# Expert results added into the output tensor itself, empty rows bounded away, the last two tiles turned on TensorE, the first tile loaded from two queues

## The chip, the cores and the metric

One Trainium2 chip, one core. The metric is the device time of one execution in microseconds. Three runs of the kernel before gave 749.35 us as their median (748.01 to 750.9).

## The reference

A transformer block over B = 8 sequences of T = 257 tokens (256 and a class token) with C = 256 channels: a token mixer with a masked weight bias, a delta-rule attention, and a mixture of experts with E = 8 experts of width FF = 512, of which each token takes the best two. Only the last part is touched by the change:

```
scores = x @ Wg.T ; topk_scores, topk_idx = top_k(scores, 2) ; p = softmax(topk_scores)
expert_out[e] = (silu(x @ W1[e].T) * (x @ W2[e].T)) @ W3[e].T
h = h + sum over the two chosen e of p_e * expert_out[e]          # x is the layer norm of h
```

The 8 x 257 x 2 = 4112 (token, expert) pairs of these inputs fall on the eight experts as 477, 728, 365, 440, 386, 513, 558 and 645 (counted from the reference's scores).

## The kernel before, in words

The program is written by hand for six engines with semaphores; the order of work on each engine is the order of its code. SP issues most plain DMAs, ACT the loads of the expert tiles, POOL (GpSimd) the indirect ones.

The experts' part works on NT = 40 tiles of 128 rows, the largest number that can be needed. Each normalised token row is scattered by POOL (34 indirect DMAs, L795) to a DRAM table `expert_in`, in the region of its expert, with two more columns: the token's number times two, and the first of its experts. SP writes 128 zero rows behind the last row of each region (L660). `start`, `row_i` and `etab` say for each tile at which row it begins and which expert it has. The inputs fill 4 + 6 + 3 + 4 + 4 + 5 + 5 + 6 = 37 tiles, eight of them partly; tiles 37, 38 and 39 hold only rows of the zero kind. A row of this kind carries a token number behind the last token, so its result goes to spare rows.

For tile n, the engines do this:

- ACT reads `row_i[n]` into a register and issues four loads of 32 partitions and one of the two extra columns (`load_tile`, L1106 to L1112). DVE turns the rows by blocks (`rows_turned`, L1667), TensorE multiplies by W1 and W2 (L2073, 8 matrix instructions in all), ACT takes Silu (L1117), DVE the product into `hid` (`gated`, L1677).
- The hidden rows are turned through DRAM: DVE turns blocks (L1682), SP stores them to `hid_rows` (L671) and loads them back in four pieces (L676), ACT puts these in order (`side_by_side`, L1121). TensorE then multiplies by W3 (`down`, L2089), two tiles behind the W1 and W2 products, and ACT scales by the gate (`result`, L1132). The last tile alone is turned by TensorE (`turn_hidden`, L2080) and copied by ACT (`transposed_hidden`, L1126).
- DVE works out where the tile's rows and gates lie (`pairs_of`, L1655 to L1662). POOL gathers the gates from the DRAM table `gates` (`gate_in`, L805), and adds the tile's result to the DRAM table `acc` with an indirect accumulating DMA (`results_out`, L816). Each add waits until the add before it has landed, since two rows of one token may be in flight. So the adds are a chain of their own.

Around this, SP stores `h` to `acc` before the experts begin (L652, one DMA in which each partition is one run of 16 KB, and L653), then zeros to its spare rows (L655, L656), then the zero rows of the eight regions (L660), then waits for the scatters and stores `gate` to `gates` (L666, 128 runs of 136 bytes). When all adds have landed, it copies `acc` to `out` (L697, eight DMAs, and L699) and waits for them. In `acc` and `gates`, token (b, t) has row p x 17 + n by partition p and column n of `h`.

The engines' programs for tiles 4 to 35 are loops; tiles 0 to 3 and 36 to 39 are written out.

Of the kernel before, what the change touches and what calls it, by code (L numbers as in the profile page):

```python
# [127 lines left out]
def vit_block(nc, x_ch, x_tok, cls_tok, tWq, tWk, tWv, tbq, tbk, tbv, w_bias, mask, out_w, out_b, ln_g, ln_b,  # L128
              aWq, aWk, aWv, aWb, aWo, conv_q, conv_k, conv_v, o_norm, Wg, W1, W2, W3, out):
    with ExitStack() as ctx:  # L130
# [13 lines left out]
        acc = nc.dram_tensor("acc", [P * NTILE + P, C], F32).ap()  # L144
        gates = nc.dram_tensor("gates", [TOPK * (P * NTILE + P), 1], F32).ap()
# [395 lines left out]
        def _(sp):  # L541
# [109 lines left out]
            by_row = acc[0:P * NTILE, :].rearrange("(p n) c -> p n c", n=NTILE)  # L651
# [4 lines left out]
            sp.dma_start(gates[TOPK * P * NTILE:, :].rearrange("(p r) o -> p (r o)", p=P), zero_rows[:, 0:TOPK]).then_inc(gates_stored, 16)  # L656
            sp.wait_ge(zslot_ready, 1)
            for e in range(E):
# [45 lines left out]
        def _(pool):  # L704
# [19 lines left out]
            st.link(nc.gpsimd.iota(token2[:, :], pattern=[[TOPK, NTILE]], base=0, channel_multiplier=TOPK * NTILE,  # L724
# [62 lines left out]
            nc.gpsimd.iota(zero_rows[:, C:C + 1], pattern=[[0, 1]], base=TOPK * P * NTILE, channel_multiplier=TOPK,  # L787
# [32 lines left out]
            pool.wait_ge(gates_stored, 32)  # L820
            for n in range(3):
                gate_in(tile(n))
            pool.wait_ge(acc_stored, 48)
# [15 lines left out]
        def _(act):  # L839
# [266 lines left out]
            def load_tile(j):  # L1106
                row = act.value_load(row_i[0:1, ds(j.n, 1)], min_val=0, max_val=E * REGION - P)
                for q in range(4):
# [15 lines left out]
            def transposed_hidden(j):  # L1124
                act.wait_ge(ht_ready, 1)
                nc.scalar.copy(hidT[:, j.slot, :], ps[:, 5, :]).then_inc(hidT_ready, 1)  # L1126
# [17 lines left out]
            act.wait_ge(etab_ready, 1)  # L1144
            act.wait_ge(zeroed, 16 * E)
            act.wait_ge(scattered, 16 * TOPK * NTILE)
            for n in range(3):
                ge(act, xsT_ready, n - 1)
                load_tile(tile(n))
# [16 lines left out]
        def _(dve):  # L1166
# [517 lines left out]
            def step(j, coming):  # L1684
                if coming is None:
                    pairs_of(j)
                    gated(j, True)
# [473 lines left out]
```

## Time and profile before

| | us |
|---|---|
| median of three runs (lowest, highest) | 749.35 (748.01, 750.9) |
| the profiled execution | 748.77 |
| its span in the profile | 747.0 |
| busy in the span: TensorE | 548.0 |
| busy in the span: VectorE (DVE) | 460.0 |
| busy in the span: ScalarE (ACT) | 300.2 |
| busy in the span: GpSimd (POOL) | 206.8 |

The span runs from the first to the last instruction of the profiled execution; 1.77 us of its time lie outside. Busy time is that of compute instructions and, on POOL, of indirect DMAs while their descriptors are made. All times below are counted from the start of the span. Lines of the profile are those of the kernel before. "SPq" and "ACTq" are DMA-issuing instructions on SP and ACT.

### The profile page before, as it was taken

The page shows a single profiled execution, that of the slowest core. Times are in us where ns is not written, and L with a number is a line of the kernel's source. Part 1 is how long each engine was busy: PE and PEld are TensorE (multiplying, and loading weights), DVE is VectorE, ACT ScalarE, POOL GpSimd, SP SyncE. Part 2 cuts the span into 40 slices and gives each one's busy share as a digit, 9 for nine tenths or more (in the row PEclk, how much of TensorE's full clock was granted, in tenths as well). Part 3 has the DMA queues.
Part 4 walks back from the last instruction along what each step waited for, and adds up shares of the span by engine and source line. Part 5 has one row for each costly group of instructions (what it writes and reads, how often), then busy time and mean ns, then how long its engine had stood idle before and what let it go on. Part 6 is the DMA issues. An engine that isn't in the chain of part 4 may idle for free.

```text
span 747.0 us, 17161 instructions
## 1 busy us (share of the span) xinstructions
PE 548.0 (73%) x6048; PEld 385.9 (52%) x6049; DVE 460.0 (62%) x1168; ACT 300.2 (40%) x657; POOL 206.8 (28%) x218
## 2 busy tenths in 40 slices
PE   2787888986799420357687868706999999999971
PEld 1565656654498310246566756602655565565540
DVE  1588989997781999994276977852434343443410
ACT  1126488886563320565384523201222323223220
POOL 2331222220003000000260003761444454544541
PEclk9798999998967575675579989858999999999985
DMA  4210112111138886203303096883666766766635
GB/s 123 57 57 16 44 43 72 50 28 44 48 84 207 222 198 169 87 4 60 76 4 117 5 353 238 313 177 79 141 143 148 154 154 145 164 147 153 153 71 127
DMA packets 111474, 87.31 MB, mean 117 GB/s; under 512 B 40704, under 2 KB 99760, under 8 KB 110896
## 3 DMA queue, kind: packets, MB, share of 16 engines
q1 hardware_dynamic: 72880, 70.54, 32.3%
q0 software_dynamic: 8640, 9.51, 7.6%
q10 hardware_dynamic: 29888, 6.35, 4.8%
q8 instruction: 45, 0.74, 0.4%
q14 instruction: 21, 0.17, 0.1%
HBM read 47.74 MB, written 36.14 MB: 112 GB/s over the span
## 4 chain that ended last, share of the span: by engine, by line
PE 46%; DVE 21%; ACT 8%; DMA 7%; issue 6%; POOL 4%; ACTq 3%; SPq 2%; POOLq 0%; DVEq 0%
PE ps L2073 15%; PE ps L2089 8%; PE ps L1759 4%; DVE arena L1258 4%; DVE arena L1340 4%; POOL expert_in L795 3%; PE ps L1960 2%; ACT arena L503 2%; PE ps L1728 2%; DVE arena L1210 2%; DMA hid_rows<-arena 2%; PE ps L1737 2%; PE ps L1777 2%; ACTq L968 2%; PE ps L1897 2%
## 5 line engine op out<-in xcount | busy, mean ns | idle before, releaser
L2073 PE MATMUL ps<-arena 128*128 x320 | 145.4, 598 | 21.2 <-DVE arena L1667 21.1
L2073 PEld LDWEIGHTS ps<-arena 128*128 128x128 f32 x320 | 61.1, 192 | 82.9 <-issue 81.1
L1677 DVE TENSOR_TENSOR arena<-arena,ps 128x512 f32<-128x512 f32 x40 | 27.5, 687 | 111.8 <-PE ps L2073 93.7
L2089 PE MATMUL ps<-arena 128*128 x320 | 79.1, 392 | 8.2 <-ACT arena L1132 6.3
L816 POOL DMA_INDIRECT acc<-arena,acc_id x40 | 63.3, 1583 | 77.0 <-DMA gate_row<-gates,gate_id 44.4
L1121 ACT COPY arena<-arena 128x512 f32<-128x512 f32 x39 | 24.1, 618 | 145.9 <-DMA arena<-hid_rows 138.4
L2089 PEld LDWEIGHTS ps<-arena 128*128 128x128 f32 x320 | 61.9, 195 | 35.6 <-issue 28.2
L1258 DVE SCALAR_TENSOR_TENSOR arena<-arena,taps 128x257 f32<-128x257 f32 x144 | 64.0, 513 | 8.3 <-ACT arena L867 8.3
L1759 PE MATMUL ps<-arena 128*128 128x257 f32 x192 | 55.4, 435 | 11.7 <-ACT arena L856 5.5
L1897 PE MATMUL ps<-arena 64*32 64x128 f32 (+1 forms) x1088 | 20.3, 283 | 48.1 <-DMA arena<-arena 44.3
L805 POOL DMA_INDIRECT gate_row<-gates,gate_id x40 | 39.1, 978 | 52.4 <-DVE gate_id L1661 42.3
L1759 PEld LDWEIGHTS ps<-arena 128*128 128x128 f32 x192 | 39.1, 213 | 25.1 <-ACT arena L867 9.9
L780 POOL TENSOR_SCALAR arena<-arena,minus 128x256 f32<-128x256 f32 x9 | 8.8, 975 | 140.5 <-PE ps L1926 136.8
L1340 DVE TENSOR_TENSOR arena<-arena 128x480 f32<-128x480 f32 (+28 forms) x62 | 43.3, 742 | 0.3
L1897 PEld LDWEIGHTS ps<-arena 64*32 64x32 f32 x1088 | 16.4, 118 | 51.5 <-DMA arena<-arena 44.5
L795 POOL DMA_INDIRECT expert_in<-arena,slot x34 | 32.9, 967 | 29.4 <-DVE slot L1597 20.3
L1728 PE MATMUL ps<-arena 128*128 128x256 f32 x128 | 32.9, 415 | 10.6 <-POOL arena L755 10.6
L994 ACT ACTIVATE arena<-arena,minus 128x256 f32<-128x256 f32 x50 | 21.7, 509 | 40.1 <-issue 39.2
L1728 PEld LDWEIGHTS ps<-arena 128*128 128x128 f32 x128 | 26.0, 209 | 16.9 <-POOL arena L755 9.2
L865 ACT COPY arena<-ps 128x257 f32<-128x257 f32 x48 | 17.8, 370 | 36.0 <-PE ps L1759 34.8
L503 ACT ACTIVATE arena<-arena,mask 128x512 f32<-128x512 f32 (+1 forms) x49 | 31.8, 736 | 0.0
L755 POOL TENSOR_TENSOR arena<-arena 128x256 f32<-128x256 f32 x16 | 11.8, 755 | 72.0 <-ACT arena L848 72.0
(219 smaller groups left out, 1067.9 us busy)
## 6 DMA issues: line engine op xcount, KB each, us to landing
arena<-in_W SPq DMA_DIRECT2D x24, 512.0 KB, 10.0
hid_rows<-arena SPq DMA_DIRECT2D x39, 256.0 KB, 2.9
arena<-hid_rows SPq DMA_DIRECT2D x156, 64.0 KB
arena<-expert_in ACTq DMA_DIRECT2D x160, 32.0 KB
gram<-arena SPq DMA_DIRECT2D x16, 144.0 KB, 3.8
arena<-gram SPq DMA_DIRECT2D x4, 576.0 KB, 10.0
arena<-arena SPq DMA_DIRECT2D x16, 144.0 KB
v_rows<-h SPq DMA_DIRECT2D x16, 136.0 KB, 10.2
```

The costliest lines, as they stand in the source:

```text
L503: last = masked(out, k, mask8[:, r, 0:1], None, *how) if how else masked(out, k, mask8[:, r, 0:1])
L795: nc.gpsimd.indirect_dma_start(out=expert_in, out_offset=bass.IndirectOffsetOnAxis(ap=slot[0:rows, k, n:n + 1], axis=0), in_=x2[0:rows, n, ...
L805: nc.gpsimd.indirect_dma_start(out=gate_row[:, j.place:j.place + 1], out_offset=None, in_=gates, in_offset=bass.IndirectOffsetOnAxis(ap=ga ...
L816: nc.gpsimd.indirect_dma_start(out=acc, out_offset=bass.IndirectOffsetOnAxis(ap=acc_id[:, j.place:j.place + 1], axis=0), in_=ys[:, j.slot, ...
L1258: last = V.scalar_tensor_tensor(out=c, in0=pre[:, n, k:T + k], scalar=taps[:, n // 2, n % 2, k:k + 1], in1=c, op0=ALU.mult, op1=ALU.add)
L1340: return tmp, V.tensor_tensor(tmp, row.unsqueeze(1).to_broadcast([P, w, m, n]), YT[p][:, 0:w, :, col].unsqueeze(3).to_broadcast([P, w, m, ...
L1677: V.tensor_tensor(o, a, b, ALU.mult).then_inc(hid_ready, 1)
L1728: last = mm(ndp[j][:, w, :], ekv[:, b.slot, s, w, j * P:(j + 1) * P], ew[:, s, :], start=(s == 0), stop=(s == 1))
L1759: last = mm(ps[0:rows, 6 + (b.slot + n) % 2, 0:T], lhsT, rhs[j], start=(j == 0), stop=(j == CJ - 1))
L1897: last = mm(ps[32 * j:32 * j + 32, 2 * (c % 2) + q, s * w:(s + 1) * w], Yc[p][half, s, j, c - c0, :], rows[half, 4 * s + j].rearrange("p r ...
L2073: last = mm(ps[:, bank + j.slot, :], xsT[:, j.slot, c * P:(c + 1) * P], w[:, ds(e, 1), c, :].rearrange("p o f -> p (o f)"), start=(c == 0) ...
L2089: last = mm(ps[:, 6, 0:C], hidT[:, j.slot, f * P:(f + 1) * P], w3[:, ds(e, 1), f, :].rearrange("p o c -> p (o c)"), start=(f == 0), stop=( ...
```

## The change

Six edits, all in the experts' part:

1. SP stores `h` to `out` (nine DMAs, rows of 1 KB) in place of `acc`; `acc` is gone, and with it the zeros to its spare rows and the copy to `out` at the end.
2. The adds go to `out`, with `bounds_check=B * T - 1` and `oob_is_err=False`: a row whose number is beyond the last token is dropped.
3. Tokens are numbered b x 257 + t (two `iota` for one). `gates` has this order too, so SP stores it with two DMAs of 1024 runs of 8 bytes and one of eight such runs.
4. SP issues the upper two of tile 0's four loads, ahead of its stores of `gates`, and ACT the lower two; both read `row_i[0]` before they wait for the zero rows and the scatters.
5. Tile 38 is turned by TensorE too: `down` of tile 37 follows `turn_hidden` of tile 38, and ACT copies tile 38 before it takes the result of tile 37. `turn_hidden` of tile 39 waits for that copy (one PSUM bank).
6. In tiles 38 and 39 DVE takes the product before `pairs_of`.

```diff
-            sp.dma_start(by_row[:, 0:2 * B, :], h[:, 0:2 * B, :]).then_inc(acc_stored, 16)
-            sp.dma_start(by_row[0:B, 2 * B, :], h[0:B, 2 * B, :]).then_inc(acc_stored, 16)
+            for b in range(B):
+                sp.dma_start(out[b, 1:T, :].rearrange("(t p) c -> p t c", p=P),
+                             h[:, 2 * b:2 * b + 2, :]).then_inc(acc_stored, 16)
+            sp.dma_start(out[:, 0, :], h[0:B, 2 * B, :]).then_inc(acc_stored, 16)
             sp.wait_ge(pool_const, 13)
-            sp.dma_start(acc[P * NTILE:, :], zero_rows[:, 0:C]).then_inc(acc_stored, 16)
...
             sp.wait_ge(etab_ready, 1)
+            row = sp.value_load(row_i[0:1, 0:1], min_val=0, max_val=E * REGION - P)
             sp.wait_ge(zeroed, 16 * E)
             sp.wait_ge(scattered, 16 * TOPK * NTILE)
+            for q in range(2, 4):
+                sp.dma_start(xs[32 * q:32 * q + 32, 0, :, :],
+                             expert_in[ds(row, P), C // 4 * q:C // 4 * (q + 1)].rearrange("(i r) k -> r i k", i=4)
+                             ).then_inc(xs_loaded[0], 16)
             sp.wait_ge(gate_ready, 1)
-            sp.dma_start(gates[0:TOPK * P * NTILE, :].rearrange("(p r) o -> p (r o)", p=P),
-                         gate[:, :, :].rearrange("p n k -> p (n k)")).then_inc(gates_stored, 16)
+            by_token = gates[0:TOPK * B * T, :].rearrange("(b r) o -> b (r o)", b=B)
+            for t in range(TT):
+                sp.dma_start(by_token[:, TOPK * (1 + P * t):TOPK * (1 + P * t + P)].rearrange("b (p k) -> p b k", k=TOPK),
+                             gate[:, 0:2 * B, :].rearrange("p (b t) k -> p b t k", t=TT)[:, :, t, :]
+                             ).then_inc(gates_stored, 16)
+            sp.dma_start(by_token[:, 0:TOPK], gate[0:B, 2 * B, :]).then_inc(gates_stored, 16)
...
-            for n in range(NT - 4, NT - 1):
+            for n in range(NT - 4, NT - 2):
                 hidden_in(tile(n - 1))
                 hidden_out(tile(n))
-            hidden_in(tile(NT - 2))
+            hidden_in(tile(NT - 3))
...
-            for b in range(B):
-                sp.dma_start(out[b, 1:T, :].rearrange("(t p) c -> p t c", p=P),
-                             by_row[:, 2 * b:2 * b + 2, :]).then_inc(stored, 16)
-            sp.dma_start(out[:, 0, :], by_row[0:B, 2 * B, :]).then_inc(stored, 16)
-            sp.wait_ge(stored, 16 * (B + 1))
...
                 nc.gpsimd.indirect_dma_start(
-                    out=acc, out_offset=bass.IndirectOffsetOnAxis(ap=acc_id[:, j.place:j.place + 1], axis=0),
-                    in_=ys[:, j.slot, :], in_offset=None, compute_op=ALU.add).then_inc(ys_stored[j.slot], 16)
+                    out=out.rearrange("b t c -> (b t) c"),
+                    out_offset=bass.IndirectOffsetOnAxis(ap=acc_id[:, j.place:j.place + 1], axis=0),
+                    in_=ys[:, j.slot, :], in_offset=None, bounds_check=B * T - 1, oob_is_err=False,
+                    compute_op=ALU.add).then_inc(ys_stored[j.slot], 16)
...
-            for n in range(NT - 4, NT):
+            for n in range(NT - 4, NT - 1):
                 turn(tile(n), tile(n - 1), tile(n - 2), tile(n + 3) if n + 3 < NT else None)
+            silu(tile(NT - 1))
+            transposed_hidden(tile(NT - 2))
+            result(tile(NT - 3))
             transposed_hidden(tile(NT - 1))
             result(tile(NT - 2))
             result(tile(NT - 1))
...
-                ffn(tile(n), known[n], tile(n - 2), known[n - 2])
+                if n < NT - 1:
+                    ffn(tile(n), known[n], tile(n - 2), known[n - 2])
+                else:
+                    ffn(tile(n), known[n], None, None)
+            turn_hidden(tile(NT - 2))
+            down(tile(NT - 3), known[NT - 3])
             turn_hidden(tile(NT - 1))
```

The first place that moves is the head of the experts' part on ACT, where it loads tiles 0 and 1. Before (L1107 reads `row_i`, L1109 loads a quarter of a tile, L1112 the two extra columns):

```order
L1107 TENSOR_LOAD row_i [waits scattered,zeroed,etab_ready]
L1107 ISA x2
L1109 ISA
L1109 DMA arena<-expert_in 32x4x64
L1109 ISA
L1109 DMA arena<-expert_in 32x4x64
L1109 ISA
L1109 DMA arena<-expert_in 32x4x64
L1109 ISA
L1109 DMA arena<-expert_in 32x4x64
L1112 ISA
L1112 DMA arena<-expert_in 128x2
```

The same place on ACT after the change:

```order
L1114 TENSOR_LOAD row_i [waits etab_ready]
L1114 ISA x2
L1120 ISA [waits scattered,zeroed]
L1120 DMA arena<-expert_in 32x4x64
L1120 ISA
L1120 DMA arena<-expert_in 32x4x64
L1123 ISA
L1123 DMA arena<-expert_in 128x2
```

The reading of the register stands ahead of the wait for the scatters, and two of the four loads have gone to SP, whose queue now reads:

```order
L662 TENSOR_LOAD row_i [waits etab_ready]
L662 ISA x2
L666 ISA [waits scattered,zeroed]
L666 DMA arena<-expert_in 32x4x64
L666 ISA
L666 DMA arena<-expert_in 32x4x64
L672 DMA gates<-gate 128x8x2 [waits gate_ready]
L672 DMA gates<-gate 128x8x2
L675 DMA gates<-gate 8x2
L679 DMA hid_rows<-arena 128x512 [waits hidB_ready]
```

The three stores of `gates` stand between tile 0's loads and the first store of hidden rows, where one store stood before.

The second place is the end on ACT, from Silu of tile 39. Before (L1117 is Silu, L1121 puts a tile's reloaded rows in order, L1126 copies a tile turned by TensorE, L1132 is a result):

```order
L1117 ACTIVATE arena<-ps 128x512 [waits hid_ready,up_ready]
L1121 COPY arena<-arena 128x4x4x32 [waits raw_loaded2]
L1132 ACTIVATE arena<-ps,gate_row 128x256 [waits gate_loaded,ys_stored1,y2_ready]
L1126 COPY arena<-ps 128x512 [waits ht_ready]
L1132 ACTIVATE arena<-ps,gate_row 128x256 [waits gate_loaded,ys_stored0,y2_ready]
L1132 ACTIVATE arena<-ps,gate_row 128x256 [waits gate_loaded,ys_stored1,y2_ready]
```

After the change (L1128, L1137 and L1143 are Silu, the copy and the result):

```order
L1128 ACTIVATE arena<-ps 128x512 [waits hid_ready,up_ready]
L1137 COPY arena<-ps 128x512 [waits ht_ready]
L1143 ACTIVATE arena<-ps,gate_row 128x256 [waits gate_loaded,ys_stored1,y2_ready]
L1137 COPY arena<-ps 128x512 [waits ht_ready]
L1143 ACTIVATE arena<-ps,gate_row 128x256 [waits gate_loaded,ys_stored0,y2_ready]
L1143 ACTIVATE arena<-ps,gate_row 128x256 [waits gate_loaded,ys_stored1,y2_ready]
```

The wait for tile 38's reload (`raw_loaded2`), which stood ahead of all three last results, has become a wait for TensorE.

## Rows read from the trace of the kernel before

**Rows 1.** Busy time of each engine in three stretches, with TensorE's granted clock and DMA share

```profile
core 0: us, PE busy (x) PEld busy (x) DVE busy (x) ACT busy (x) POOL busy (x), PEclk, DMA share, GB/s
651.00:711.00 60.00, 60.00 (x186) 34.92 (x185) 23.73 (x71) 17.84 (x36) 29.41 (x24) 1.00 0.68 152
711.00:731.00 20.00, 14.69 (x46) 9.58 (x44) 2.64 (x9) 4.00 (x8) 8.27 (x6) 0.83 0.36 67
```

**Rows 2.** Timeline of SP at the end: start us, us, queue line op

```profile
736.27 5.31 SPq L697 DMA_DIRECT2D out<-acc  x8
741.63 0.71 SPq L699 DMA_DIRECT2D out<-acc  x1
```

**Rows 3.** Timeline of POOL: adds of tiles 5 and 6, then 36 to 39

```profile
556.78 1.58 POOL L816 DMA_INDIRECT acc<-arena,acc_id  x1 [2.08 <-DMA gate_row<-gates,gate_id]
562.07 1.59 POOL L816 DMA_INDIRECT acc<-arena,acc_id  x1 [1.85 <-DMA acc<-arena,acc_id]
...
716.47 1.59 POOL L816 DMA_INDIRECT acc<-arena,acc_id  x1 [1.39 <-DMA acc<-arena,acc_id]
...
723.10 1.58 POOL L816 DMA_INDIRECT acc<-arena,acc_id  x1 [3.64 <-ACT arena L1132]
727.12 1.57 POOL L816 DMA_INDIRECT acc<-arena,acc_id  x1 [2.44 <-DMA acc<-arena,acc_id]
732.47 1.55 POOL L816 DMA_INDIRECT acc<-arena,acc_id  x1 [3.79 <-issue]
```

**Rows 4.** DMAs on `acc`, nearly all of them POOL's 40 adds: issue to landing

```profile
DMA to landing us min/median/max: 3.7/4.3/5.8
```

**Rows 5.** DMAs on the gates, nearly all of them POOL's 40 gathers

```profile
L805 POOL DMA_INDIRECT gate_row<-gates,gate_id x40: 942/978/1012, 517.6 to 718.5; - x40
...
DMA to landing us min/median/max: 1.4/2.4/9.5
```

**Rows 6.** Timeline of the last tiles on SP, ACT and TensorE

```profile
713.08 0.34 SPq L671 DMA_DIRECT2D hid_rows<-arena  x1
713.52 0.62 ACT L1121 COPY arena<-arena 128x512 f32<-128x512 f32 x1 [2.80 <-DMA arena<-hid_rows]
...
716.51 1.89 PE L2089 MATMUL ps<-arena 128*128 x8
...
718.23 0.60 PE L2080 MATMUL ps<-ident,arena 128*128 128x128 f32 x4
...
721.33 0.62 ACT L1121 COPY arena<-arena 128x512 f32<-128x512 f32 x1 [5.74 <-DMA arena<-hid_rows]
...
722.57 3.20 PE L2089 MATMUL ps<-arena 128*128 x8 [3.73 <-ACT arena L1132]
...
730.31 0.47 ACT L1132 ACTIVATE arena<-ps,gate_row 128x256 f32<-128x256 f32 x1 [4.03 <-PE ps L2089]
```

**Rows 7.** Timeline of the first tiles: last scatter, loads, turn, Silu of tile 0

```profile
501.33 0.85 POOL L795 DMA_INDIRECT expert_in<-arena,slot  x1 [0.30 <-issue]
503.49 0.33 SPq L666 DMA_DIRECT2D gates<-gate  x1
504.39 1.87 ACTq L1109 DMA_DIRECT2D arena<-expert_in  x4
506.42 0.36 ACTq L1112 DMA_DIRECT2D arena<-expert_in  x1
...
508.11 0.45 DVE L1667 STREAM_TRANSPOSE arena<-arena 128x256 f32<-128x256 f32 x1 [11.03 <-DMA arena<-expert_in]
...
514.40 0.60 ACT L1117 ACTIVATE arena<-ps 128x512 f32<-128x512 f32 x1
```

**Rows 8.** Timeline of SP: store of `h`, and the zero rows

```profile
480.00 0.34 SPq L652 DMA_DIRECT2D acc<-h  x1
...
489.56 8.24 SPq L660 DMA_DIRECT2D expert_in<-arena  x8
```

**Rows 9.** DMA queue of ACT: packets, MB, share of 16 engines' span

```profile
q10 hardware_dynamic: 29888, 6.35, 4.8%
```

More of the change, by code:

```diff
@@ L143, in vit_block @@
         v_rows = nc.dram_tensor("v_rows", [G, HG, CH, TP], F32).ap()
-        acc = nc.dram_tensor("acc", [P * NTILE + P, C], F32).ap()
-        gates = nc.dram_tensor("gates", [TOPK * (P * NTILE + P), 1], F32).ap()
+        gates = nc.dram_tensor("gates", [TOPK * (B * T + P), 1], F32).ap()
         ident = sb("ident", [P, P])
@@ L650, in _ @@
             sp.wait_ge(var_ready, 3 * B + 2)
-            by_row = acc[0:P * NTILE, :].rearrange("(p n) c -> p n c", n=NTILE)
-            sp.dma_start(by_row[:, 0:2 * B, :], h[:, 0:2 * B, :]).then_inc(acc_stored, 16)
-            sp.dma_start(by_row[0:B, 2 * B, :], h[0:B, 2 * B, :]).then_inc(acc_stored, 16)
+            for b in range(B):
+                sp.dma_start(out[b, 1:T, :].rearrange("(t p) c -> p t c", p=P),
+                             h[:, 2 * b:2 * b + 2, :]).then_inc(acc_stored, 16)
+            sp.dma_start(out[:, 0, :], h[0:B, 2 * B, :]).then_inc(acc_stored, 16)
             sp.wait_ge(pool_const, 13)
-            sp.dma_start(acc[P * NTILE:, :], zero_rows[:, 0:C]).then_inc(acc_stored, 16)
-            sp.dma_start(gates[TOPK * P * NTILE:, :].rearrange("(p r) o -> p (r o)", p=P), zero_rows[:, 0:TOPK]).then_inc(gates_stored, 16)
+            sp.dma_start(gates[TOPK * B * T:, :].rearrange("(p r) o -> p (r o)", p=P), zero_rows[:, 0:TOPK]).then_inc(gates_stored, 16)
             sp.wait_ge(zslot_ready, 1)
@@ L723, in _ @@
                            allow_small_or_imprecise_dtypes=True).then_inc(pool_const, 1)
-            st.link(nc.gpsimd.iota(token2[:, :], pattern=[[TOPK, NTILE]], base=0, channel_multiplier=TOPK * NTILE,
+            st.link(nc.gpsimd.iota(token2[:, 0:2 * B], pattern=[[TOPK * T, B], [TOPK * P, TT]], base=TOPK,
+                                   channel_multiplier=TOPK, allow_small_or_imprecise_dtypes=True))
+            st.link(nc.gpsimd.iota(token2[:, 2 * B:NTILE], pattern=[[0, 1]], base=0, channel_multiplier=TOPK * T,
                                    allow_small_or_imprecise_dtypes=True))
@@ L786, in _ @@
             st.link(nc.gpsimd.memset(zero_rows, 0.0))
-            nc.gpsimd.iota(zero_rows[:, C:C + 1], pattern=[[0, 1]], base=TOPK * P * NTILE, channel_multiplier=TOPK,
+            nc.gpsimd.iota(zero_rows[:, C:C + 1], pattern=[[0, 1]], base=TOPK * B * T, channel_multiplier=TOPK,
                            allow_small_or_imprecise_dtypes=True).then_inc(pool_const, 1)
@@ L1103, in _, with row_of, load_tile @@
             nc.scalar.activation(gexp[:, :], gexp[:, :], ACT.Exp).then_inc(ge_ready, 1)
-            def load_tile(j):
-                row = act.value_load(row_i[0:1, ds(j.n, 1)], min_val=0, max_val=E * REGION - P)
-                for q in range(4):
+            def row_of(j):
+                return act.value_load(row_i[0:1, ds(j.n, 1)], min_val=0, max_val=E * REGION - P)
+            def load_tile(j, row=None, groups=4):
+                if row is None:
+                    row = row_of(j)
+                for q in range(groups):
                     act.dma_start(xs[32 * q:32 * q + 32, j.slot, :, :],
@@ L1144, in _ @@
             act.wait_ge(etab_ready, 1)
+            first = row_of(tile(0))
             act.wait_ge(zeroed, 16 * E)
             act.wait_ge(scattered, 16 * TOPK * NTILE)
-            for n in range(3):
+            load_tile(tile(0), first, 2)
+            for n in range(1, 3):
                 ge(act, xsT_ready, n - 1)
@@ L1682, in hidden_turned, with step @@
                 V.transpose(hidB[:, j.slot, :], hid[:, j.slot, :]).then_inc(hidB_ready, 1)
-            def step(j, coming):
-                if coming is None:
+            def step(j, coming, by_pe=False):
+                if by_pe:
+                    if coming is not None:
+                        rows_turned(coming)
+                    gated(j, True)
                     pairs_of(j)
-                    gated(j, True)
                 else:
@@ L1701, in _ @@
             for n in range(NT - 4, NT):
-                step(tile(n), tile(n + 1) if n < NT - 1 else None)
+                step(tile(n), tile(n + 1) if n < NT - 1 else None, n >= NT - 2)
         @block.tensor
@@ L2078, in turn_hidden @@
                 pe.wait_ge(hid_ready, j.n + 1)
+                pe.wait_ge(hidT_ready, j.n)
                 for f in range(FJ):
```

6 lines of the change are left out of this document (3 added, 3 removed).

## The prediction

> **What bounds the kernel now.** I read the windows first. In the loop of the experts' part TensorE is busy for 60.00 of 60 us at full clock [rows 1]: nothing the change does to DMA, POOL or DVE can gain there, it can only lose. The reader should see that the gains must lie at the two ends, where TensorE has nothing to do or waits.
>
> The end, read backwards. SP issues the copy `out<-acc` from 736.27 to 742.34 [rows 2], and the span ends at 747.0. The first of these DMAs could not go before the last add had landed, so the last add, started at 732.47, landed by about 736.2: 3.8 us after its start [rows 3], near the 3.7 that is the shortest of all [rows 4]. The adds are a chain: while TensorE keeps to its period, two of them start 5.29 us apart [rows 3], though one lands 4.3 us after its start in the median [rows 4]. So some 0.8 to 1.0 us pass from a landing to the next add's start. The loop's own period is 5.16 us: from the add of tile 5 to that of tile 36 it is (716.47 - 556.78) / 31 = 5.15 [rows 3]. POOL's chain thus runs with nearly no slack. That matters for the rival below.
>
> Ahead of the last adds stands the detour of tile 38 through DRAM: stored at 713.08, put in order at 721.33 [rows 6], 8.25 us, in which TensorE has little left, so that its granted clock falls to 0.83 in the mean of this stretch [rows 1] and a product by W3 takes 3.20 us instead of 1.89 [rows 6].
>
> The start: the last scatter is issued at 501.33, SP is let go at 503.49, but ACT's first load goes at 504.39, because it reads the register only then. Four loads and the extra columns take until 506.78, the turn starts at 508.11, Silu of tile 0 at 514.40 [rows 7].
>
> **The change, part by part.** The sum is made against the profiled execution, 748.77 us (span 747.0), which is 0.58 below the median of three.
>
> *The copy at the end.* Removed whole. The span ended 10.7 us after the add had landed (747.0 - 736.27). What remains is one wait and the end of the program, of which the trace shows no row of its own; between 0 and 1 us, I take 0.5. Gain 10.2, bounds 9.7 to 10.7.
>
> *The stores of `h`, now to `out`.* Eight DMAs of 0.66 us issue and one of 0.71 (as 5.31 / 8 and the ninth of [rows 2]) in place of two short ones. Begun at 480.00 they are issued by 486.0; the zero rows behind them go at 489.56 [rows 8], released by the end of the routing. Cover 3.5 us, less a short store. Cost 0. If the 1 KB rows filled SP's queue for longer, the zero rows would land later and hold the loads of tile 0: up to +2. The second `iota` has more than 400 us of cover. The adds wait for these stores, 40 us later.
>
> *The head.* Reading the register ahead of the waits: ACT starts at 503.49 rather than 504.39, gain 0.90. Two loads fewer on ACT: 2 x 0.47 (1.87 / 4) = 0.93 [rows 7], while SP issues its two at the same time. Together ACT is 1.83 ahead, for tile 0 and for all that it issues next, and Silu of tile 0 is issued behind its loads of tile 2. Bounds 0 to 1.83. The turn starts 1.3 us behind the last issue (508.11 - 506.78), so it is the issuing that the loads wait for. The Trainium skill (DMA: Bandwidth & Descriptors, Rules for kernel authors) speaks against this edit: transfers to disjoint partition halves serialise, and several issuers save only the issue time. By that rule taken at its first half the 0.93 is lost and only 0.90 stays; by the rows the issue time is just what is being paid, so I take all of it.
>
> *The stores of `gates`.* 2056 runs of 8 bytes in place of 128 of 136 bytes. On ACT's queue a packet of 212 bytes in the mean took 0.048 x 16 x 747 / 29888 = 19 ns of an engine [rows 9]. 129 for each of 16 engines are 2.4 us at that price, and three times that if such a short write costs 57 ns. They stand behind tile 0's loads in SP's queue and are gone before SP's next store, that of hidden rows, some 10 us later. But they share the engines with ACT's load of tile 1. I take 0; bound +2 (then the head's gain is lost). The Trainium skill (DMA: Bandwidth & Descriptors, Specifications) wants 512 bytes or more in a run, since shorter ones are read, modified and written; no run before shows an 8 byte store by itself, and it would make this bound likelier.
>
> *The adds.* Dropping rows takes work from POOL or adds some. For a full tile I take no change; this is the open price, with one end below (a tile with few rows lands sooner) and one above (the check costs time on POOL). The issue takes 1.58 us now, a gather without accumulation 0.98 [rows 3, 5]. Tiles 37 to 39 will have no row left, and tile 36 has five. Their price lies between a landing with nothing moved and that of a full tile, 4.3 us from the start [rows 4]. The nearest row is a gather of 128 four-byte values: 2.4 us, of which 0.98 are issue, so 1.4 behind it [rows 5]. I take 1.58 + 1.4 = 3.0; ends 2.2 and 4.4.
>
> *The last two tiles.* TensorE ends W1 and W2 of tile 39 at 716.5 [rows 6], and what follows is, at full clock:
> - turns tile 38 (0.60): 717.1. The bank and the copy count that it waits for are free, tile 37 having been put in order at 713.52.
> - W3 of tile 37 (1.89): 719.0; its result (0.47): 719.5. It stood behind the 721.33 copy; it is 2.8 us earlier now. ACT's copy of tile 38 lies beside the product.
> - turns tile 39: 719.6. W3 of tile 38: 721.6, result 722.1. W3 of tile 39: 724.1, result 724.6 instead of 730.31 + 0.47 = 730.8.
>
> So ACT gains 6.2 us, but POOL cannot follow: **the adds are late next**. Add 36 starts at 716.47 as before and lands at 719.5 (3.0); add 37 can start 0.8 behind both that and its result, 720.3; lands 723.3; add 38 at 724.1, lands 727.1; add 39 at 727.9, lands 730.9. Before, the last landed at 736.27: gain 5.4. With adds as slow as full ones (4.4) the starts are 721.7, 726.9, 732.1, the landing 736.5: gain -0.2. With 2.2 the results become the limit as well: landing 728.5, gain 7.8. What SP and DVE no longer do for tile 38 (a store, four loads, one turn) had nobody waiting. The product ahead of `pairs_of` in tile 39 changes nothing, as the product waits for W2 anyway; the gather of its gates, some 2.4 us, still ends before 724.1.
>
> *Sum:* 748.77 - 10.2 - 1.8 - 5.4 = 731.4. Against the median that would be 731.9; I forecast 731.5.
>
> **The rivals.**
>
> *A: adds without rows cost what full ones do.* Sum: 10.2 + 1.8 - 0.2 = 11.8, time 737.0. For it: the engine's software still walks over 128 numbers. Against: nothing is moved, and a gather lands 1.9 us sooner than an add. Chance 0.17.
>
> *B: the head gains nothing or little*, because the halves of tile 0 serialise (then 732.3), or the 8 byte stores delay tile 0 or 1 (then 733.2 to 733.4). For it: 2056 small packets at the moment that the pipeline fills. Against: engines that are nearly idle there. Chance 0.17.
>
> *C: slower than before.* The bound makes each full add longer on POOL. The chain has nearly no slack, but a result waits only for the add two tiles before, so a lag of some 3.5 us builds up at no cost; after that each further x us per add costs TensorE x us per tile. Over 36 adds: 36x - 3.5, and about that again is felt at the end, where POOL alone finishes. It passes the 17.4 us gained at x = 0.58, with 1.58 becoming 2.16. At x = 1.0 the time is 731.4 + 32.5 = 764. For it: the trace has no bounded DMA at all. Against: one comparison for each of 128 numbers is little beside the making of as many descriptors, and `acc` and `out` have the same rows of 1 KB. Chance 0.04. At x = 0.2 it would be 735, inside the range.
>
> *D: the change doesn't do what it says*, the rows not being dropped but sent somewhere: same time as A, counted there.
>
> **How the numbers follow.** Forecast 0.60 at 731.5, own range 728 to 734 (ends of the empty add, and of the program's end). A 0.17 at 737, B 0.17 at 732.3 to 733.4, C 0.04, rest 0.02. The range 727.5 to 738 takes in the forecast, B, A, and leaves out C and what is beyond the bounds. A measurement can tell 0.5% from no change, 3.7 us: below 745.6 is faster. A, B and the forecast all lie there, and also C up to x = 0.49: faster 0.95, same 0.02, slower 0.03.
>
> **What the profile after would show.** No DMA on SP behind the last add, and the span ending within 1 us of its landing. Silu of tile 0 at about 512.6. The loop's period at 5.16 and L821 at 1.58 us each; more would speak for C. The last result at about 722.8 (724.6 less the head's 1.8), and three last adds that start 3.8 us apart; 5.2 would be A. The forecast is wrong if the adds' period in the loop exceeds TensorE's, or if tile 0's turn starts no sooner than 507.2.

## The result, and the profile after

| | before | after |
|---|---|---|
| median of seven runs (lowest, highest) | 748.01 (745.29, 752.64) | 740.63 (737.12, 743.8) |
| the profiled execution, its span | 748.77, 747.0 | 738.29, 736.5 |
| ratio after / before, 95% interval | | 0.9883 (0.9852 to 0.9913) |

The change makes the kernel faster, by 1.2% as a ratio and by 7.4 us between the medians, where 17.4 us were forecast. The forecast of 731.5 and its range up to 738 were wrong. The profiled execution after is one of its faster ones, 2.3 us below the median.

The end, as SP, POOL and the closing instructions of the program show it. First POOL's timeline after:

```profile
712.14 1.58 POOL L821 DMA_INDIRECT out<-arena,acc_id  x1 [1.61 <-ACT arena L1143]
...
717.07 1.59 POOL L821 DMA_INDIRECT out<-arena,acc_id  x1 [2.06 <-ACT arena L1143]
...
720.89 1.58 POOL L821 DMA_INDIRECT out<-arena,acc_id  x1 [0.75 <-issue]
724.46 1.57 POOL L821 DMA_INDIRECT out<-arena,acc_id  x1 [1.99 <-DMA out<-arena,acc_id]
728.88 1.55 POOL L821 DMA_INDIRECT out<-arena,acc_id  x1 [2.86 <-issue]
```

Against [rows 3]: each bounded add takes POOL 1.58 us as before, and the last three start 3.57 and 4.42 us apart. The chain of waits after gives the landings of the adds of tiles 36, 37 and 38, start and us:

```profile
717.07 3.00 DMA out<-arena,acc_id
...
720.89 2.76 DMA out<-arena,acc_id
...
724.46 2.71 DMA out<-arena,acc_id
```

An add with no row left lands 2.7 us from its start, where a full one takes 4.3 in the median [rows 4]. What follows the last of them stands only among the closing instructions (line L130 in both kernels; ns, start). Before:

```profile
L130 POOLq DRAIN  x1: 8674/8674/8674, 732.2 to 732.2; - x1
L130 SPq COMPARE_BRANCH  x1: 38/38/38, 746.6 to 746.6; - x1
```

After:

```profile
L130 POOLq DRAIN  x1: 7662/7662/7662, 728.7 to 728.7; - x1
L130 SPq COMPARE_BRANCH  x1: 41/41/41, 731.7 to 731.7; - x1
L130 SPq EVENT_SEMAPHORE  x1: 17/17/17, 736.5 to 736.5; - x1
```

SP is through at 731.7, when the last add has landed. The span ends at 736.5, because all engines pass their last semaphore only behind POOL's drain, which ends at 728.7 + 7.66 = 736.4. Before, it ended at 732.2 + 8.67 = 740.9, under the copy of [rows 2].

The start, in the timeline after (compare [rows 7]):

```profile
503.62 0.92 SPq L666 DMA_DIRECT2D arena<-expert_in  x2
503.64 0.95 ACTq L1120 DMA_DIRECT2D arena<-expert_in  x2
504.60 1.05 SPq L672 DMA_DIRECT2D gates<-gate  x2
504.75 0.36 ACTq L1123 DMA_DIRECT2D arena<-expert_in  x1
...
505.88 2.49 ACTq L1120 DMA_DIRECT2D arena<-expert_in  x4
...
510.42 0.45 DVE L1683 STREAM_TRANSPOSE arena<-arena 128x256 f32<-128x256 f32 x1 [13.29 <-DMA arena<-expert_in]
...
511.96 0.45 DVE L1683 STREAM_TRANSPOSE arena<-arena 128x256 f32<-128x256 f32 x1 [1.10 <-DMA arena<-expert_in]
```

Tile 0 is completely issued by 505.1, 1.7 us sooner than before, but is turned at 510.42, 2.3 us later: the extra columns, issued at 504.75 behind SP's short writes, need 5.65 us. Tile 1's four loads take 2.49 us to issue instead of 1.8. The chain of waits has the extra columns as

```profile
504.75 5.65 DMA arena<-expert_in
```

The loop is as before, as the windows show (compare [rows 1]): in the second stretch the granted clock is 0.97 where it was 0.83. TensorE had no wait of more than 0.8 us between its last products there; before, it had one of 3.73 us [rows 6].

```profile
core 0: us, PE busy (x) PEld busy (x) DVE busy (x) ACT busy (x) POOL busy (x), PEclk, DMA share, GB/s
...
651.00:711.00 60.00, 60.00 (x187) 35.23 (x186) 24.24 (x71) 17.16 (x35) 29.58 (x24) 1.00 0.65 149
711.00:731.00 20.00, 12.86 (x51) 8.52 (x49) 1.96 (x8) 4.76 (x10) 9.82 (x7) 0.97 0.12 25
```

### The profile page after: what moved, and what is told of

Its sections match the earlier page's. It is cut to its first block, busy times and chain, and to the rows that moved or that the text cites. A ratio compares the mean times of both kernels' runs of the same rounds, so it can differ in the third digit from the quotient of the medians.

```text
span 736.5 us, 17208 instructions
## 1 busy us (share of the span) xinstructions
PE 542.9 (74%) x6052; PEld 383.0 (52%) x6053; DVE 459.5 (62%) x1167; ACT 299.7 (41%) x657; POOL 207.5 (28%) x219
## 4 chain that ended last, share of the span: by engine, by line
PE 46%; DVE 21%; DMA 8%; ACT 8%; issue 7%; POOL 4%; SPq 2%; ACTq 2%; POOLq 0%; DVEq 0%
PE ps L2091 16%; PE ps L2108 8%; PE ps L1777 4%; DVE arena L1274 4%; DVE arena L1356 4%; POOL expert_in L800 3%; PE ps L1978 3%; ACT arena L502 2%; DVE arena L1226 2%; PE ps L1746 2%; ACTq L975 2%; PE ps L1755 2%; PE ps L1915 2%; PE ps L1795 2%; DMA hid_rows<-arena 2%
## 5 line engine op out<-in xcount | busy, mean ns | idle before, releaser
L2091 PE MATMUL ps<-arena 128*128 x320 | 145.6, 599 | 23.3 <-DVE arena L1683 23.3
L2091 PEld LDWEIGHTS ps<-arena 128*128 128x128 f32 x320 | 61.2, 192 | 85.2 <-issue 83.4
L1693 DVE TENSOR_TENSOR arena<-arena,ps 128x512 f32<-128x512 f32 x40 | 27.5, 688 | 115.2 <-PE ps L2091 108.2
L1132 ACT COPY arena<-arena 128x512 f32<-128x512 f32 x38 | 23.5, 618 | 141.4 <-DMA arena<-hid_rows 141.4
L821 POOL DMA_INDIRECT out<-arena,acc_id x40 | 63.3, 1583 | 56.4 <-ACT arena L1143 28.7
L2108 PE MATMUL ps<-arena 128*128 x320 | 76.0, 380 | 3.3 <-ACT arena L1143 2.1
L2108 PEld LDWEIGHTS ps<-arena 128*128 128x128 f32 x320 | 60.3, 190 | 28.6 <-issue 22.4
L1777 PE MATMUL ps<-arena 128*128 128x257 f32 x192 | 53.7, 423 | 11.8 <-ACT arena L863 5.5
L1777 PEld LDWEIGHTS ps<-arena 128*128 128x128 f32 x192 | 37.8, 207 | 25.0 <-ACT arena L874 10.3
L1746 PE MATMUL ps<-arena 128*128 128x256 f32 x128 | 32.2, 409 | 10.5 <-POOL arena L760 10.5
L1746 PEld LDWEIGHTS ps<-arena 128*128 128x128 f32 x128 | 25.8, 206 | 16.3 <-POOL arena L760 8.4
L760 POOL TENSOR_TENSOR arena<-arena 128x256 f32<-128x256 f32 x16 | 11.8, 756 | 69.9 <-ACT arena L855 69.9
```

The costliest lines, as they stand in the source:

```text
L821: nc.gpsimd.indirect_dma_start(out=out.rearrange("b t c -> (b t) c"), out_offset=bass.IndirectOffsetOnAxis(ap=acc_id[:, j.place:j.place + ...
L1693: V.tensor_tensor(o, a, b, ALU.mult).then_inc(hid_ready, 1)
L1746: last = mm(ndp[j][:, w, :], ekv[:, b.slot, s, w, j * P:(j + 1) * P], ew[:, s, :], start=(s == 0), stop=(s == 1))
L1777: last = mm(ps[0:rows, 6 + (b.slot + n) % 2, 0:T], lhsT, rhs[j], start=(j == 0), stop=(j == CJ - 1))
L2091: last = mm(ps[:, bank + j.slot, :], xsT[:, j.slot, c * P:(c + 1) * P], w[:, ds(e, 1), c, :].rearrange("p o f -> p (o f)"), start=(c == 0) ...
L2108: last = mm(ps[:, 6, 0:C], hidT[:, j.slot, f * P:(f + 1) * P], w3[:, ds(e, 1), f, :].rearrange("p o c -> p (o c)"), start=(f == 0), stop=( ...
```

## The experiments

These rows leave two theories. **G**: the 2056 writes of 8 bytes hold up tile 0. **D**: POOL's drain of some 4.7 us behind the last landing is the new end. The part of the program before the experts' part ends at times that differ by up to 6 us between profiled executions (the cast to `etab` starts between 493.7 and 499.4). So the traces are compared from the first load of tile 0 on, or from the last product of DVE, and the medians beside that. The experiments were run in three sets, each with its own runs of the kernel before; ratios are against these. So a median of one set is set beside one of another only with its ratio.

### Two queues alone

```diff
# on the kernel before: edit 4, one store of gates as it was
+            row = sp.value_load(row_i[0:1, 0:1], min_val=0, max_val=E * REGION - P)
...
+            for q in range(2, 4):
+                sp.dma_start(xs[32 * q:32 * q + 32, 0, :, :], ...
-            for n in range(3):
+            load_tile(tile(0), first, 2)
+            for n in range(1, 3):
```

> The kernel before with only the early reading of the register and the two queues for tile 0 (one store of gates with 128 runs behind them). Theory G: the turn of tile 0 comes at about 506.3, 1.8 us sooner than 508.11, Silu of tile 0 at 512.6, and the time is 1 to 2 us below the kernel before, less than 0.3%. Rival H: no sooner than 507.2, or later than 508.1 if the halves get in each other's way.

Measured: 746.26 us against 749.46, ratio 0.996 (0.9927 to 0.9994). Its timeline:

```profile
504.34 0.92 SPq L667 DMA_DIRECT2D arena<-expert_in  x2
...
507.36 0.45 DVE L1678 STREAM_TRANSPOSE arena<-arena 128x256 f32<-128x256 f32 x1 [9.51 <-DMA arena<-expert_in]
```

The turn comes 3.02 us behind SP's first load. Before it came 508.11 - 503.49 = 4.62 us behind the same moment, the release of SP; the product of tile 0 moved by as much (9.6 us from the release instead of 11.5). At tile 0 the edit is worth what the sum said, 1.6 to 1.9 us; the two halves of it, the early register and the second queue, were not measured apart. No harm from the halves shows in the trace; the Trainium skill's rule on disjoint halves (DMA: Bandwidth & Descriptors, Rules for kernel authors) counts bandwidth, and here the issue time was paid, which the same table grants.

### Gates stored earlier, and later

```diff
# on the changed kernel, early: the three stores of gates
+            sp.wait_ge(gate_ready, 1)   # and the stores
             sp.wait_ge(zeroed, 16 * E)
             sp.wait_ge(scattered, 16 * TOPK * NTILE)
# late
             hidden_out(tile(0))
+            sp.wait_ge(gate_ready, 1)   # and the stores
```

> The changed kernel with its three stores of gates moved ahead of SP's waits for the zero rows and the scatters; nothing else moved. Theory G: it was the 2056 short writes, queued at the moment tile 0 is loaded, that held the load of the extra columns (5.65 us to land) and of tile 1; away from there tile 0 is turned at about 506.5 to 507 (1.3 us behind the last issue), 3.5 to 4 us sooner than the changed kernel's 510.42, and the time falls by 3 to 4 us. Rival H: the two queues side by side are themselves what is slow, since transfers to disjoint halves serialise; then the turn stays near 510 and the time at that of the changed kernel.

> The changed kernel with the three stores of gates behind the first store of hidden rows (some 12 us later). Theory G: the turn of tile 0 comes as early as with the stores moved ahead (506.5 to 507); but the short writes now stand before the reload of tile 0's hidden rows in the same queue, so part of it, 1 to 3 us, comes back there. Rival H: turn near 510 as in the changed kernel.

Measured: early 739.54 us (0.9882, 0.9846 to 0.9918), late 743.54 us (0.9914, 0.9885 to 0.9944). In both the turn of tile 0 comes 2.8 us behind the first load, in the changed kernel 6.8: theory G holds and rival H falls. But the time did not fall by the 3 to 4 us expected of the early kernel (its ratio is that of the changed kernel, 0.9883), because the cost went elsewhere. The chain of waits of the early kernel has the last scatter:

```profile
504.36 4.98 DMA expert_in<-arena,slot
```

Before the change it took 2.02 us (from 501.33 to the release of SP), and the first load follows it. So the short writes cost 3.0 us here in front of the load instead of behind it. In the late kernel they stand before the reload of tile 0's hidden rows; the first add starts 27.1 us behind the first load there, 22.8 in the early kernel. Three places, and a price of 3 to 4 us in each.

### The gate's place as a third column

```diff
# on the changed kernel
-ROW = C + 2
+ROW = C + 3
+            st.link(nc.gpsimd.tensor_copy(x2[:, :, C + 2], gate_at[:, :]))
-            by_token = ...        # three stores, 2056 runs
+            sp.dma_start(gates[0:TOPK * P * NTILE, :].rearrange("(p r) o -> p (r o)", p=P),
+                         gate[:, :, :].rearrange("p n k -> p (n k)")).then_inc(gates_stored, 16)
-                                ids[:, j.place, 0:1], ALU.add)
+                                ids[:, j.place, 2:3], ALU.add)
```

> The changed kernel with gates stored as before (one DMA, 128 runs of 136 bytes): the gate's place travels as a third extra column with each row, rows of 1036 bytes instead of 1032. Theory G: the turn of tile 0 comes 2.8 to 3.0 us after the first load is issued (6.8 in the changed kernel), the product of tile 0 3.4 us sooner, with no other place paying for it; time 2 to 3.5 us below the changed kernel, some 737. Rival: the number of writes is not the cause, only the position of a store between the loads; then the turn stays at 6.8.

Measured: 736.45 us (734.09 to 738.47) against 750.3, ratio 0.9814 (0.9776 to 0.9851). This version beats both kernels. Its timeline:

```profile
503.33 0.92 SPq L667 DMA_DIRECT2D arena<-expert_in  x2
503.35 0.95 ACTq L1122 DMA_DIRECT2D arena<-expert_in  x2
504.31 0.42 SPq L671 DMA_DIRECT2D gates<-gate  x1
...
506.44 0.45 DVE L1685 STREAM_TRANSPOSE arena<-arena 128x256 f32<-128x256 f32 x1 [9.63 <-DMA arena<-expert_in]
```

A store stands in the same place, with 128 runs, and the turn comes 3.1 us behind the first load. The extra columns need 1.96 us instead of 5.65:

```profile
504.46 1.96 DMA arena<-expert_in
```

So it is not the store's place, nor its bytes (17 KB here, 16 KB in the changed kernel), but that they go in 2056 runs of 8 bytes and not in 128 of 136. The number of runs and their length change together here and were not told apart. The Trainium skill (DMA: Bandwidth & Descriptors, Specifications) wants runs of 512 bytes or more; 136 bytes are short by that rule too, but 128 of them cost nothing that the trace shows.

What is lost at tile 0 stays lost. The add of tile 4 starts 48.7 to 50.3 us behind the first load in the four kernels that begin like the changed one, and 44.0 to 46.2 in the three with the gate column. From the start of the last scatter to the product of tile 39 it is 215.5 to 216.9 us in the former and 211.6 to 214.1 in the latter.

### Twice as many short writes

```diff
# on the changed kernel: each of the two stores again, to a second table
+                sp.dma_start(by_token2[:, ...], gate[...]).then_inc(gates_stored, 16)
```

> The changed kernel with the two stores of 1024 short runs issued twice, the second time to another DRAM table (4104 short runs instead of 2056). Theory G: if the short writes are what delays the extra columns of tile 0 by some 3.7 us, twice as many delay them by 7 us or more: the turn of tile 0 comes at 10 to 11 us behind the first load (6.6 to 7.1 in the changed kernel, 3.0 without them), and the time rises by 3 to 4 us over the changed kernel. Rival: the delay belongs to the place of a store and not to the number of its runs; then the turn stays at about 7.

Measured: 741.9 us against 749.25, ratio 0.9902 (0.9868 to 0.9936). The expected rise of 3 to 4 us and the turn at 10 us or more did not come; taken alone, the turn is where the rival had it. Its timeline:

```profile
507.54 0.95 ACTq L1126 DMA_DIRECT2D arena<-expert_in  x2
...
508.65 0.36 ACTq L1129 DMA_DIRECT2D arena<-expert_in  x1
509.59 1.76 SPq L678 DMA_DIRECT2D gates<-gate  x2
...
513.82 0.45 DVE L1689 STREAM_TRANSPOSE arena<-arena 128x256 f32<-128x256 f32 x1 [13.71 <-DMA arena<-expert_in]
...
520.44 0.44 DVE L1689 STREAM_TRANSPOSE arena<-arena 128x256 f32<-128x256 f32 x1 [6.17 <-DMA arena<-expert_in]
```

The second pair is issued behind tile 0's extra columns and does not touch them: the turn stays at 6.3 us. It hits tile 1, which is turned 12.9 us behind the first load instead of 8.3 in the changed kernel. So short writes hold up what is issued just behind them, and it is the gate column that excludes the rival, which blamed the store's place. Of these 4.6 us nothing is left at the add of tile 4 (48.2 us behind the first load, changed kernel 48.7): a delay of tile 1 alone disappears in the waits of tiles 0 to 3, one of tile 0 does not.

### TensorE kept busy before tile 0

```diff
# on the kernel with the gate column
+            for n in range(18):
+                mm(ps[:, 7, 0:C], ident[:, :], w1[:, 0, 0, 0:C], start=True, stop=True)
```

> The kernel with the gate column (gates in 128 runs), and 18 products of 128x256 on TensorE whose result nobody reads, between the end of the routing and tile 0, so that TensorE does not stand idle there. Without them TensorE comes to tile 0 at a granted clock of 0.5 and its 8 matrix instructions take 5.5 us instead of 3.4. Theory: the product of tile 0 comes about 7.7 us behind the first load (9.6 with the column alone) and the time falls by 1 to 2 us to about 735. Rival: the first tiles are held by ACT's issuing and by the hidden rows' way through DRAM, and the time does not move by more than 0.5 us.

Measured: 737.08 us (0.9852, 0.9806 to 0.9898), no gain over the column alone; the product of tile 0 comes 9.4 us behind the first load instead of 9.6, though the granted clock in its products by W1 and W2 was now 1.00 (508.4 to 512.2) and had been 0.64 (507 to 513 in the kernel with the column). The rival holds: ACT issues the loads of tile 2 until 512.3, then loads the table of Silu (1.28 us), and Silu of tile 0 starts at 513.64.

### The turn by itself, with the bound, and undone

```diff
# on the kernel before: edits 5 and 6 alone; then the bound as well
-                    in_=ys[:, j.slot, :], in_offset=None, compute_op=ALU.add)
+                    in_=ys[:, j.slot, :], in_offset=None, bounds_check=P * NTILE - 1, oob_is_err=False,
+                    compute_op=ALU.add)
```

> The kernel before with only edits 5 and 6 (tile 38 turned by TensorE, the order on ACT and DVE). Theory: the last result comes 8.1 us behind the product of tile 39 as in the changed kernel (before: 14.0 us), but the adds of the three empty tiles still move 128 rows each and land 3.7 us or more after their start, with 0.8 us from a landing to the next start, so the last add starts 13 us or more behind that product (before: 15.7, and 13.3 with two queues alone; changed kernel: 11.5) and the gain is 0 to 2.5 us. Rival: the result was the limit, not the adds; then the last add starts about 10 us behind the product and 5 us are gained.

> As the kernel before with edits 5 and 6, and the bound on the adds to acc (rows behind the last token are dropped); acc, its copy at the end and the loads of tile 0 stay as before. Theory: the adds of the empty tiles land in 2.7 to 3.0 us, the last add starts 11.5 to 12 us behind the product of tile 39, 1.5 us or more sooner than with the turn alone, each bounded add still takes 1.58 us on POOL, and the drain stays hidden under the copy: 14.2 us from the last add's start to the end. Rival: the early landing comes from writing to the output rather than from the bound; then as with the turn alone.

> The kernel with the gate column, and edits 5 and 6 undone (tile 38's hidden rows go through DRAM again). It gives the price of the turn beside the bounded adds. Theory: the last result comes 10 to 14 us behind the product of tile 39 instead of 8.06, it is then the result and no longer the adds that is last, the last add starts 13 us or more behind that product instead of 12.0, and 1 to 4 us are lost. Rival: the chain of adds is the limit in both, and the difference is below 0.5 us.

| | median, us | ratio (interval) | last result behind the product of tile 39 | last add's start behind it | end of the span behind it |
|---|---|---|---|---|---|
| before | 748.01 | | 14.0 | 15.7 | 30.2 |
| two queues alone (end as before) | 746.26 | 0.996 (0.9927 to 0.9994) | 9.9 | 13.3 | 27.5 |
| turn alone | 747.68 | 0.9966 (0.9936 to 0.9997) | 8.05 | 11.7 | 26.1 |
| turn and bound | 746.21 | 0.9956 (0.9927 to 0.9984) | 8.06 | 11.9 | 25.0 |
| changed kernel | 740.63 | 0.9883 (0.9852 to 0.9913) | 8.06 | 11.5 | 19.1 |
| gate column | 736.45 | 0.9814 (0.9776 to 0.9851) | 8.06 | 12.0 | 19.6 |
| gate column, turn undone | 739.15 | 0.9893 (0.9849 to 0.9937) | 9.0 | 12.3 | 19.9 |

The last column measures the copy's removal without the rest of the change: from turn and bound to the changed kernel the end comes 5.9 us sooner behind the product of tile 39. Of these, 0.4 us are the last add's sooner start, and 5.5 the copy.

The chain of waits at the end of the kernel with the turn alone, where every add still moves 128 rows; these are the adds of tiles 35, 36 and 37:

```profile
718.38 3.78 DMA acc<-arena,acc_id
...
722.43 3.55 DMA acc<-arena,acc_id
...
726.41 3.86 DMA acc<-arena,acc_id
```

And of the kernel with turn and bound, which still adds to `acc`, tiles 36, 37 and 38:

```profile
719.50 3.00 DMA acc<-arena,acc_id
...
723.29 2.75 DMA acc<-arena,acc_id
...
726.82 2.74 DMA acc<-arena,acc_id
```

The bound is what makes an empty tile's add land at 2.7 us, not the output as its target. But full adds that move beside nothing else land at 3.6 to 3.9, and the next starts 0.3 to 0.4 us behind the landing where it was 0.8 in the other. Whether the bound has a part in that longer gap isn't shown. So the price of an empty add is nearly the same with and without the bound: from the add of tile 36 to that of tile 39 it is 12.4 us without and 11.8 with it. What the bound gives is that the last add lands sooner, 1.1 us at the end of the span in these traces; the ratios (0.9966 and 0.9956) do not tell the two kernels apart. Both expectations missed here: the turn alone did not leave the last add at 13 us or more, and the bound did not bring it 1.5 us forward. The price of the turn hangs on how long the detour of tile 38 takes, which differs by execution: in three kernels without the turn the rows were put in order 4.6, 3.3 and 2.4 us behind the product of tile 39. Where the wait was shorter the products by W3 that follow are also faster: the last results came 4.0 and 4.5 us apart in before (721.85, 725.80, 730.31), 2.7 and 2.8 with two queues alone (720.53, 723.27, 726.11). The granted clock from 716.6 to 731 was 0.76 in before, where TensorE had stood idle for 3.7 us, and 0.99 with two queues alone, where it was 2.5 us. The trace of before, from which the sum was made, is the one in which the detour was longest. The medians of the last two rows differ by 2.7 us in the turn's favour, their profiled executions by 0.3 us at the end. The traces fit the rival (below 0.5 us), the medians the expected 1 to 4 us, and the intervals of the two ratios touch: what the turn is worth beside the bounded adds stays open between these.

### What the drain waits for

```diff
# on the changed kernel, at the end of POOL's program
+            pool.wait_ge(ys_stored[1], 16 * (NT // 2))
# and in a second kernel also
+            nc.gpsimd.memset(arena[:, 36500:43400], 0.0)
```

> The changed kernel, in which POOL waits for the landing of its last add before its program ends. In both kernels so far POOL's closing drain ended 4.65 us after the last add had landed (started at 732.2 and 728.7, lengths 8.67 and 7.66, landings 736.27 and 731.7). Theory D: the drain has about 4.6 us of work that begin only when the last indirect DMA has landed, so a drain begun at the landing lasts about 4.6 us and the time stays as it is, within 0.5 us. Rival: the drain has a length of its own of 7.7 us or more from its start, then the time rises by 3 us; or it is short once nothing is in flight (below 1 us, as the first drain of the program with 0.19), then the time falls by 4 us.

> The changed kernel, in which POOL waits for the landing of its last add and then clears 6900 values per partition (5.8 us at the rate of the one that takes 7.36 us for 8704), with no other purpose, before its program ends. Theory D1: the 4.85 us that the drain takes behind a landing are work that starts with the drain on POOL itself; then they follow the clearing, and the span ends some 11 us behind the landing, 6 us later than the changed kernel. Theory D2: they run on by themselves from the landing, beside the clearing; then the drain is short and the span ends 6 to 6.5 us behind the landing, 1 to 1.5 us later than the changed kernel.

Measured: with the wait 739.28 us (0.9869, 0.9837 to 0.99), with wait and clearing 746.48 us (0.9971, 0.9936 to 1.0007). Closing instructions of the first:

```profile
L130 POOLq COMPARE_BRANCH  x1: 41/41/41, 735.0 to 735.0; - x1
...
L130 POOLq DRAIN  x1: 4850/4850/4850, 735.2 to 735.2; - x1
```

Of the second, with POOL's timeline ahead of it:

```profile
734.95 5.85 POOL L844 MEMSET arena<- 128x6900 f32 x1 [1.23 <-DMA out<-arena,acc_id]
...
L130 POOLq DRAIN  x1: 10722/10722/10722, 734.9 to 734.9; - x1
```

Begun at the landing the drain takes 4.85 us, and the time stays: from the last add's start the span ends 8.0 us later with the wait, 7.6 in the changed kernel. With the clearing in between it ends at 745.6, 4.8 us behind the clearing's end at 740.8: the work belongs to POOL's drain and comes after all else on POOL, it does not run on from the landing by itself (D1 and not D2).

### Without the last three adds

Left out: the adds of tiles 37 to 39, which have no row of a token, and one wait of ACT for them.

```diff
             for n in range(NT - 4, NT):
-                results_out(tile(n))
+                if n == NT - 4:
+                    results_out(tile(n))
```

> The changed kernel without the adds of tiles 37, 38 and 39, which hold no row of any token for these inputs (left out: these three adds, and one wait of ACT for them). Theory D and the chain of adds together: POOL's drain ends 4.65 us after tile 36's add has landed, about 7.7 us after its start and before TensorE is done, so the span ends within 1.5 us of the last result, about 10 us sooner than the changed kernel. Rival: TensorE and ACT end at the same time as the adds allow; then 3 us or less are gained.

Measured: 735.8 us (734.22 to 737.02), ratio 0.9807 (0.9759 to 0.9856). Closing instructions:

```profile
L130 POOLq DRAIN  x1: 8950/8950/8950, 723.8 to 723.8; - x1
...
L130 ACTq DRAIN  x1: 508/508/508, 729.8 to 729.8; - x1
L130 SPq COMPARE_BRANCH  x1: 41/41/41, 730.4 to 730.4; - x1
```

The chain of adds is confirmed as what ends last in the changed kernel: without three of them, which move nothing, the medians differ by 4.8 us, and in the traces the span ends 10.7 us behind the product of tile 39 instead of 19.1. The rival's price was "3 us or less"; the 10 us expected did not come either, since the drain is again the end (723.8 + 8.95 = 732.75, 2.4 us behind SP), not TensorE and ACT. The gather issued right ahead of it, at 723.97, landed 2.4 us later, and the drain ended 6.4 us behind that landing, not 4.8. Why stays open.

## Why the prediction was wrong

**The copy at the end: mis-sized, and the largest miss.** The step said "what remains is one wait and the end of the program ... between 0 and 1 us, I take 0.5". It is POOL's drain: 736.5 less the landing at 731.7, 4.8 us. The gain was 10.7 - 4.8 = 5.9, not 10.2: a miss of 4.3 us. The step from turn and bound to the changed kernel gives 5.5. The drain stood in the trace of before, 8.67 us from 732.2, among the closing instructions, wholly hidden by the copy. I had asked of each cost what hides it, but not what the removed copy itself was hiding.

**The stores of `gates`: mis-sized.** The step said "I take 0; bound +2". The price of a short packet was taken from ACT's queue, 19 ns in the mean for 212 bytes, and those are loads from DRAM, not writes to it. At that price the sum had 2.4 us for these stores, which is nearer to what was measured than the 0 taken. So the step that failed is the overlap above all: the writes were to run beside the loads at no cost, on engines "nearly idle there", and the load issued 0.15 us behind them took 5.65 us instead of 1.96. The experiments show 3 to 4 us in whichever place the writes stand: the product of tile 0 comes 9.5 us behind the first load without them and 13.0 with them. In the changed kernel rival B thus came true in its second form, beyond its bound, and so did the prediction's sign of being wrong at the start: tile 0's turn began at 510.42, later than 507.2.

**The head: right.** Two queues and the early register gave 1.6 to 1.9 us at tile 0 alone, against 1.83; in the changed kernel the stores of `gates` took it back.

**The stores of `h`: right.** They were issued from 479.80 to 486.5, and the zero rows followed at 489.86 as before.

**The adds: right in size, the gain smaller than it looked.** The empty add took 2.7 to 3.0 us (I took 3.0), with 0.8 to the next start, but 1.7 before the last one, where I had 0.8 too; the sooner landings and the longer last gap cancel, which is luck. From the product of tile 39, the last result came at 8.06 us and the starts of the adds follow the worked-out ones to within 0.4 us, once the late head is added. Rivals A and C fell: the last starts were 3.6 to 4.4 us apart and not 5.2, no add got longer on POOL (1.58), and the period in the loop stayed, 164.8 us from the add of tile 4 to that of tile 36, before 165.1. Yet the reason given for a cheap empty add, that nothing is moved, is the smaller part: with the turn alone, adds of 128 rows were 4.0 to 4.3 us apart in the same place, because nothing else was moving. The 5.2 us of rival A belong to the loop. And 5.4 us were counted against one execution of before whose detour was long and whose clock had fallen; another ends 2.4 us sooner: with two queues alone, whose end is that of before, the last add starts 13.3 us behind the product of tile 39 instead of 15.7.

Put together for the profiled execution: 731.4 + 4.3 (drain) + 1.8 + 0.6 (the head's gain lost, and the last product 0.6 us later than before) = 738.1; it took 738.29. The medians differ by less than the profiled executions, 7.4 against 10.5 us, because the profiled execution before was 0.8 us above its median and the one after 2.3 below.

## What to carry to other kernels

When the last transfer of a program is taken away, look in the trace at what every engine's closing instructions do beneath it, and for an engine that issued indirect DMAs above all. Count the contiguous runs of a DMA and not only its bytes, and look at who shares the 16 engines in that moment, in its own queue or another; here moving such a store only moved its price, and fewer, longer runs removed it. Take the length of a wait on DMA from more than one execution before counting on its removal.

## What was not expected of the hardware

- POOL's drain at the end of a program with indirect DMAs took 7.65 to 8.95 us from its start, and 4.85 us when nothing was in flight; POOL's first drain in the same program took 0.19 us.
- 2056 writes of 8 bytes (16 KB) delayed a transfer issued 0.15 us behind them on another queue by some 3.7 us, and a scatter's landing by 3.0 us.
- An accumulating indirect DMA whose rows all lie beyond its bound still takes POOL 1.58 us and lands at 2.7 us. An unbounded one of 128 rows takes POOL the same 1.58 us and lands at 3.5 to 3.9 us where little else moves, 4.3 in the loop's median.
